# Second cross-attention: K^T and q in plain fp32, scores as two products of 32 rows

### What is the reference?

```python
def _L1_xattn_ref(q, k, v, Wq, bq, Wk, bk, Wv, bv, Wo, bo):
    N_HEADS = 16; D_K = 16            # D_MODEL 256
    def proj(x, W, bias):
        y = jnp.einsum('bsd,ed->bse', x, W) + bias
        return y.reshape(b, -1, N_HEADS, D_K).transpose(0, 2, 1, 3)
    qh, kh, vh = (proj(q, Wq, bq), proj(k, Wk, bk), proj(v, Wv, bv))
    scores = jnp.einsum('bhqd,bhkd->bhqk', qh, kh) / np.sqrt(D_K)
    attn = jax.nn.softmax(scores, axis=-1)
    ...
x = x + _L0_xattn_ref(ctx, _layernorm(x), ...)
x = x + _L0_attn_ref(_layernorm(x), ...)      # a scan and a feed-forward
x = x + _L0_ffn_ref(_layernorm(x), ...)       # 8 experts
x = x + _L1_xattn_ref(_layernorm(x), ctx_1024, ctx_1024, ...)
x = x + _L1_attn_ref(...); x = x + _L1_ffn_ref(...)
```

### Which lines change?

K^T of the second attention is stored once, in fp32 (`kT1`), by one ScalarE instruction per piece, and `k1_lo` is gone. q is stored in fp32 (`q1T`) with two masked copies in place of four split ones. A tile's scores are two fp32 products of 32 rows (two heads), one for each chunk of 512 keys. The weights are widened so that the pieces of odd key chunks come out with their halves of 64 rows swapped; the two products of one tile so stand 64 rows apart, and they write two banks of PSUM.

```diff
-GRP1 = P // (2 * D1)
+TURN = P // 2
+WK1 = P + TURN
...
         def k1_piece(n):
-            return n % 2, slice((n // 2) * 512, (n // 2 + 1) * 512), banks[n % 2]
+            ft, chunk = n % 2, n // 2
+            return ft, chunk % 2, slice(chunk * CHUNK, (chunk + 1) * CHUNK), banks[n % 2]
...
             def k1_mm(n):
-                    pe.wait_ge(sem("klo1"), 2 * (n - 1))
+                    pe.wait_ge(sem("kT1"), n - 1)
...
-                fs = slice(ft * P, (ft + 1) * P)
+                fs = slice(ft * WK1 + odd * TURN, ft * WK1 + odd * TURN + P)
...
-            def score(l, i):
...
-                for part in range(2):
-                    for c in range(S // 512):
-                        mm = pe.matmul(scores(l, i)[:, c * 512:(c + 1) * 512],
-                                       qstack[part][:, b, h:h + 2, :],
-                                       kstack[:, grp, b * S + c * 512:b * S + (c + 1) * 512],
-                                       start=(part == 0), stop=(part == 1))
+            def score1(i):
+                b, r = divmod(i, TILES // B)
+                if i % 8 == 0:
+                    pe.wait_ge(sem("kT1"), i // 2 + 4)
+                if i == 0:
+                    pe.wait_ge(sem("q1T"), 2)
+                if i >= 2:
+                    pe.wait_ge(sem("exp1"), i - 1)
+                g, x = divmod(r, 2)
+                for c in range(S // CHUNK):
+                    at = TURN * ((g + c) % 2) + 2 * D1 * x
+                    rows_ = slice(at, at + 2 * D1)
+                    mm = pe.matmul(scores(1, i)[:, c * CHUNK:(c + 1) * CHUNK], q1T[rows_, b, g],
+                                   kT1[rows_, g // 2, b * S + c * CHUNK:b * S + (c + 1) * CHUNK],
+                                   start=True, stop=True)
+                mm.then_inc(sem("score1"), 1)
...
-            def k1_hi(n):
...
-                for half in range(2):
-                    rows_ = slice(64 * half, 64 * half + 64)
-                    act.activation(kstack[rows_, 2 * ft + half, keys], bank[rows_, :], ACT.Identity,
+            def k1_up(n):
+                ft, odd, keys, bank = k1_piece(n)
+                act.wait_ge(sem("k1_mm"), n + 1)
+                act.activation(kT1[:, ft, keys], bank[:], ACT.Identity,
+                               bias=col("bk1", KT * odd + ft)).then_inc(sem("kT1"), 1)
...
-            for x in range(GRP1):
-                act.activation(q1_stack(0, x), q1_sb, ACT.Copy,
-                               scale=const("headmask")[:, x:x + 1]).then_inc(sem("q1_hi"), 1)
+            act.activation(q1_part(0), q1_sb, ACT.Copy,
+                           scale=const("headmask")[:, 0:1]).then_inc(sem("q1T"), 1)
...
-            def k1_lo(n):
-                (VectorE: low part of a piece; all 16 calls of it go)
...
-            for x in range(GRP1):
-                dve.wait_ge(sem("q1_hi"), x + 1)
-                dve.scalar_tensor_tensor(q1_stack(1, x), q1_sb, const("headmask")[:, x:x + 1],
-                                         q1_stack(0, x).bitcast(F32), ALU.mult,
-                                         ALU.subtract).then_inc(sem("q1_lo"), 1)
+            dve.wait_ge(sem("q1_sb"), 1)
+            dve.tensor_scalar(q1_part(1), q1_sb, const("headmask")[:, 1:2], None,
+                              ALU.mult).then_inc(sem("q1T"), 1)
```

More of the change, by code:

```diff
@@ L48 @@
 COLS = [("alog", KT), ("cout", KT), ("dskip", KT), ("b1", E0), ("abq", KT), ("abk", KT), ("abv", KT),
-        ("bk1", KT), ("bv1", KT), ("bq1", H1 * D1 // 64),
+        ("bk1", 2 * KT), ("bv1", KT), ("bq1", H1 * D1 // 64),
         ("qnw", 1), ("knw", 1)]
-CONSTS = [("ident", P), ("headmask", GRP1), ("pairmask", 2 * D1), ("theta0", P), ("iota", E1)]
+CONSTS = [("ident", P), ("headmask", 2), ("pairmask", 2 * D1), ("theta0", P), ("iota", E1)]
 ROOTS = ["lnA", "lnB", "rmB", "rmC", "lnC", "lnD", "lnE", "lnF"]
@@ L102, in new @@
             return place(name, shape, dt, region(4 * int(np.prod(shape[1:]))))
-        r_ctx = region(4 * 2 * KT * B * S + 4 * 4 * KT * 512)
+        wcols = (512, KT * WK1 + D)
+        r_ctx = region(4 * 2 * KT * B * S + 4 * 2 * KT * sum(wcols))
         ctx_hi = place("ctx_hi", [P, KT, B * S], F32R, r_ctx)
@@ L107, in build @@
         r_w = r_ctx + 8 * KT * B * S
-        wkv_hi = [place(f"wkv_hi{l}", [P, KT, 512], F32R, r_w + l * 8 * KT * 512) for l in range(2)]
-        wkv_lo = [place(f"wkv_lo{l}", [P, KT, 512], F32R, r_w + (2 * l + 1) * 4 * KT * 512) for l in range(2)]
+        wkv_hi = [place(f"wkv_hi{l}", [P, KT, wcols[l]], F32R, r_w + l * 8 * KT * wcols[0]) for l in range(2)]
+        wkv_lo = [place(f"wkv_lo{l}", [P, KT, wcols[l]], F32R,
+                        r_w + l * 8 * KT * wcols[0] + 4 * KT * wcols[l]) for l in range(2)]
         wgu = place("wgu", [P, E1 + 1, KT, 2 * F1], F32, r_ctx)
         watt = place("watt", [P, 4, KT, D], F32, r_ctx + 4 * (E1 + 1) * KT * 2 * F1)
-        assert ((E1 + 1) * KT * 2 * F1 + 4 * KT * D) * 4 <= 8 * KT * B * S + 16 * KT * 512
+        assert ((E1 + 1) * KT * 2 * F1 + 4 * KT * D) * 4 <= 8 * KT * B * S + 8 * KT * sum(wcols)
         wo0 = new("wo0", [P, 8, D])
@@ L117, in build @@
         kstack = place("kstack", [P, 4, B * S], F32R, r_k)
+        kT1 = place("kT1", [P, KT, B * S], F32, r_k)
         wdn = place("wdn", [P, E1 + 1, D], F32, r_k)
@@ L123, in build @@
         ctx_raw = place("ctx_raw", [P, 4, KT, CHUNK], F32, r_pt)
-        wkv_raw = [place(f"wkv_raw{l}", [P, KT, 512], F32, r_pt + 4 * 4 * KT * CHUNK + l * 4 * KT * 512)
+        wkv_raw = [place(f"wkv_raw{l}", [P, KT, wcols[l]], F32, r_pt + 4 * 4 * KT * CHUNK + l * 4 * KT * 512)
                    for l in range(2)]
@@ L133, in build @@
         wq0 = place("wq0", [P, KT, H0 * D0], F32, r_p)
-        qstack = [new(f"qstack_{x}", [P, B, H0, T], F32R) for x in ("hi", "lo")]
+        r_q = region(4 * B * H0 * T)
+        qstack = [place("qstack_hi", [P, B, H0, T], F32R, r_q), new("qstack_lo", [P, B, H0, T], F32R)]
+        q1T = place("q1T", [P, B, H1 // 4, 2, T], F32, r_q)
         rw0 = new("rw0", [P, KT, E0])
@@ L234, in build, with q1_part @@
         q1_sb = wide[:, 0:512].rearrange("p (b g t) -> p (b g) t", g=4, b=B)
-        def q1_stack(part, x):
-            return qstack[part][:].rearrange("p b (g x) t -> p (b g) x t", x=GRP1)[:, :, x]
+        def q1_part(y):
+            return q1T[:].rearrange("p b g y t -> p (b g) y t")[:, :, y]
         small = {}
@@ L383, in k1_mm @@
             def k1_mm(n):
-                ft, keys, bank = k1_piece(n)
+                ft, odd, keys, bank = k1_piece(n)
                 if n == 0:
@@ L413, in v1_mm @@
                             mm = pe.matmul(banks[2 + i % 2][:, 0:D], x[:, k, i * P:(i + 1) * P],
-                                           w[:, k, D:2 * D], start=(m == 0 and k == 0),
+                                           w[:, k, KT * WK1:KT * WK1 + D], start=(m == 0 and k == 0),
                                            stop=(m == 2 and k == KT - 1))
@@ L451, in q_turn, with score0 @@
                 mm.then_inc(sem("q_turn0"), 1)
-            def score(l, i):
+            def score0(i):
                 b, r = divmod(i, TILES // B)
-                if i == 0 and l == 0:
+                if i == 0:
                     pe.wait_ge(sem("q_lo0"), 4)
                     pe.wait_ge(sem("klo0"), NKEY)
-                if i == 1 and l == 0:
+                if i == 1:
                     pe.wait_ge(sem("klo0"), NCTX - 4)
-                if i == 8 and l == 0:
+                if i == 8:
                     pe.wait_ge(sem("klo0"), NCTX)
[L463 to L466, removed]
                 if i >= 2:
-                    pe.wait_ge(sem(f"exp{l}"), i - 1)
+                    pe.wait_ge(sem("exp0"), i - 1)
                 h = 2 * r
@@ L472, in score @@
                     for c in range(S // 512):
-                        mm = pe.matmul(scores(l, i)[:, c * 512:(c + 1) * 512],
+                        mm = pe.matmul(scores(0, i)[:, c * 512:(c + 1) * 512],
                                        qstack[part][:, b, h:h + 2, :],
@@ L476, in score @@
                                        start=(part == 0), stop=(part == 1))
-                mm.then_inc(sem(f"score{l}"), 1)
+                mm.then_inc(sem("score0"), 1)
+            def score1(i):
+                b, r = divmod(i, TILES // B)
+                if i % 8 == 0:
+                    pe.wait_ge(sem("kT1"), i // 2 + 4)
+                if i == 0:
+                    pe.wait_ge(sem("q1T"), 2)
[9 more added lines that the diff above has]
+                mm.then_inc(sem("score1"), 1)
             def p_turn(l, i):
@@ L501, in inv_spread @@
                 elif g == 0:
-                    pe.wait_ge(sem("klo1"), 16)
+                    pe.wait_ge(sem("kT1"), 8)
                 for j in range(4):
@@ L537, in attention @@
                 for i in range(TILES + 6):
-                    if i < TILES and (l == 1 or i >= 2):
-                        score(l, i)
```

(65 more changed lines are left out.)

### Where does the old version spend its time?

How to read it: one execution, slowest core, us unless ns; L and a number is a source line. 1 busy time by engine, 2 the same in 40 slices (tenths; PEclk the granted TensorE clock), 3 DMA queues, 4 the chain that set the end, 5 groups by cost and what they waited for, 6 DMA issues and landing times.

```text
span 233.1 us, 3967 instructions
## 1 busy us (share of the span) xinstructions
PE 207.5 (89%) x1482; PEld 164.2 (70%) x1482; DVE 163.9 (70%) x336; ACT 119.8 (51%) x237; POOL 30.8 (13%) x39
## 2 busy tenths in 40 slices
PE   0899979579999999999999998999999876979994
PEld 0758657457767676688877896787777754769992
DVE  2655998999757584438858879996878453376774
ACT  4556767578665665016456278886666213011120
POOL 1269945500000000010000000000000000000000
PEclk9999999799999999999999999999999999599998
DMA  6994000000000000094000000894002700000000
GB/s 201 414 403 167 0 1 4 0 0 3 0 0 3 0 0 3 0 368 174 1 0 1 3 0 0 337 430 180 3 0 54 336 0 0 0 3 0 0 3 24
DMA packets 4034, 18.16 MB, mean 78 GB/s; under 512 B 808, under 2 KB 1712, under 8 KB 2992
## 3 DMA queue, kind: packets, MB, share of 16 engines
q1 hardware_dynamic: 4016, 17.91, 19.6%
HBM read 17.78 MB, written 0.13 MB: 77 GB/s over the span
## 4 chain that ended last, share of the span: by engine, by line
PE 72%; DVE 16%; ACT 5%; issue 4%; DMA 2%; POOL 0%; SPq 0%; DVEq 0%
PE wide L473 13%; PE bank L489 12%; PE wide L561 7%; PE bank L378 7%; PE bank L523 6%; PE bank L561 6%; PE bank L530 3%; DVE kstack L996 3%; PE bank L738 3%; PE bank L396 2%; DVE nmx L1027 2%; PE bank L413 2%; PE bank L556 2%; PE wide L646 2%; PE wide L594 2%
## 5 line engine op out<-in xcount | busy, mean ns | idle before, releaser
L1027 DVE TENSOR_REDUCE nmx<-wide 128x1 f32<-128x1024 f32 x32 | 39.2, 1224 | 15.0 <-PE wide L473 14.8
L803 ACT ACTIVATE prob<-wide,nmx 128x1024 f32<-128x1024 f32 x32 | 35.7, 1116 | 8.6 <-DVE nmx L1027 8.3
L489 PE MATMUL bank<-consts,prob 128*128 128x128 f32 x256 | 33.7, 274 | 1.0 <-ACT vals L782 0.5
L489 PEld LDWEIGHTS bank<-consts,prob 128*128 128x128 f32 x256 | 29.4, 140 | 6.7 <-issue 1.2
L813 ACT ACTIVATE pt<-bank 128x512 f32<-128x512 f32 x32 | 19.1, 595 | 18.3 <-PE bank L489 18.3
L473 PE MATMUL wide<-kstack,qstack_hi 128*128 128x512 f32 x64 | 23.9, 455 | 4.8 <-DVE qstack_lo L1005 2.2
L312 POOL TENSOR_TENSOR sm<-sm,half 128x1 f32<-128x1 f32 x8 | 4.4, 554 | 155.4 <-DVE sm L941 149.1
L1054 DVE COPY pt<-bank 128x512 f32<-128x512 f32 x32 | 21.8, 681 | 4.1 <-PE bank L489 4.1
L473 PE MATMUL wide<-kstack,qstack_lo 128*128 128x512 f32 x64 | 20.5, 402 | 0.0
L561 PEld LDWEIGHTS bank<-zT,wgu 128*128 128x128 f32 x136 | 17.5, 192 | 2.0 <-issue 1.4
L561 PE MATMUL bank<-zT,wgu 128*128 128x128 f32 x136 | 18.0, 276 | 0.8 <-DVE hid L1307 0.7
(11 more groups left out here) (196 smaller groups left out, 377.2 us busy)
## 6 DMA issues: line engine op xcount, KB each, us to landing
wgu<-in_wgu SPq DMA_DIRECT2D x1, 2304.0 KB, 15.8
wdn<-in_wdn SPq DMA_DIRECT2D x1, 2176.0 KB, 7.6
w<-in_w SPq DMA_DIRECT2D x2, 1024.0 KB, 7.5
wgu<-in_wgu SPq DMA_DIRECT2D x1, 2048.0 KB, 9.3
ctx_raw<-in_ctxT SPq DMA_DIRECT2D x3, 512.0 KB, 8.0
wkv_raw<-in_wkv SPq DMA_DIRECT2D x2, 512.0 KB, 6.1
wq<-in_wq SPq DMA_DIRECT2D x1, 1024.0 KB, 7.1
wo<-in_wo SPq DMA_DIRECT2D x1, 1024.0 KB, 11.6
```

Source lines behind the costliest of these rows:

```text
L489: mm = pe.transpose(tr_ps[hf][:, j * P:(j + 1) * P], prob[:, i % 3, kt * P:(kt + 1) * P], ident)
L803: act.activation(prob[:, i % 3], scores(l, i)[:], ACT.Exp, bias=nmx[:, l, i:i + 1], accum_out=sums[:, l, i:i + 1]).then_inc(sem(f"exp{l}"), 1)
L1027: dve.tensor_reduce(nmx[:, l, i:i + 1], scores(l, i)[:], AX.X, ALU.max, negate=True).then_inc(sem(f"nmx{l}"), 1)
```

### What were the times without the change?

| what | value |
|---|---|
| time of the three runs, median | 234.35 us |
| span of the profiled execution | 233.1 us |
| TensorE busy | 207.5 us (89%) |
| VectorE busy | 163.9 us (70%) |
| ScalarE busy | 119.8 us (51%) |
| L1020 `k1_lo`, VectorE, 16 of them | 12.0 us, mean 750 ns |
| L772 `k1_hi`, ScalarE, 16 of them | 10.9 us, mean 683 ns |
| L1027 row maximum, VectorE, 32 of them | 39.2 us, mean 1224 ns |
| L1054 copy of transposes, VectorE, 32 of them | 21.8 us, mean 681 ns |

### What was predicted before the run?

TensorE was taken to bound the second attention, and steps waiting for each other the stretch ahead. Savings of 2.0, 1.1 and 1.5 us, in all 4.6 of 234.35, gave 230.0 us, range 227.8 to 236.0.

### Faster or slower?

The kernel now needs 0.66% less time.

The changed kernel takes 233.19 us (median of 14; 234.64 before): the ratio is 0.9934, with a 95% interval of 0.9912 to 0.9957, so about 1.5 us faster. In 8 of its 27 executions in this study, 3 of these 14 among them, it took 244.0 to 245.5 us, with TensorE at half its clock (0.50 granted) for some 20 us of the second attention in the two that were traced, while the 44 of the kernel before lie between 233.2 and 236.6 us; the ratio leaves these 8 out, so that the gain is that of the other executions alone, and no run shows what decides it.

The account below looks back on a forecast made before the run.

Parts of the forecast that it names:

- The 0.4 us at each of five places: Ahead of the second attention: removing k1_lo, about 0.75 us each on the chain, counted as 0.4 us per place, 2.0 us.
- as the column groups do: Values' 32 products in the second attention: 1.75 us against some 7.3 one by one, so four column groups run side by side.
- the slower outcomes that were priced: Second attention's scores: products one after another, 1.82 us, about 242; or partly overlapped, 1.4 us, near 235; chance of slower 0.21.
- the term of the attention: Inside the second attention: a tile's scores fall from 1.15 to about 1.0 us, some 1.5 us over the tiles.

### Why was the prediction right in its direction and wrong in its size?

The main cause of the small gain: the change wins 2.74 us ahead of the second attention and gives 1.31 us of it back inside, because products of 32 rows delay the weight load of the transposes that follow, 0.15 us in each of 13 tiles. The measured times are 234.64 us before and 233.19 after. With everything of the change kept but the scores done as four fp32r products of 128 rows (K^T and q stored as fp32r for it), the kernel took 0.9868 of the time before (0.992 for the changed kernel on the same chip), its transposes 0.87 us in place of 1.02 and its attention 39.13 us in place of 40.57.

- *VectorE's splitting of K^T stands on the chain ahead of the attention, and leaving it out gives 2.0 us there.* The mechanism was right, the size too high: with this work alone left out of the kernel before, the stretch ahead of the attention shrank by 1.27 us. The 0.4 us at each of five places was an estimate. Some 0.4 us more (2.74 less 1.27 and less the 1.06 of the next point) came ahead of q's matmuls from a part that the sum left out; it is most likely the one ScalarE pass over a piece in place of two, as these passes stood on the chain when only VectorE's work was left out, but no run takes that alone.
- *Two instructions for q in place of eight give 1.1 us before the first score.* Right: from the end of q's matmuls to the first row maximum 4.26 us became 3.20.
- *Products in different row groups run side by side, if they do as the column groups do.* Right: with both products put on the same 32 rows a tile's scores took 1.91 us in place of 1.06, and the kernel 246.57 us. So the slower outcomes that were priced, about 242 us with one product after the other and near 235 with scores of 1.4 us, did not come.
- *Scores fall from 1.15 to about 1.0 us a tile, and this gives 1.5 us over the tiles.* This is the step that failed, the term of the attention: the scores came close (1.06 us), but the sum took the transposes' 0.87 us as given. They became 1.02 us in 13 of the 16 tiles; all 16 together went from 14.62 to 16.47 us on the chain, 1.85 more, and the attention as a whole grew by 1.31. The scores, too, gave less than the 1.5 us: the 13 of them that stand on the chain there went from 14.26 to 13.78 us, 0.48 less. (The 1.5 does not come out of its own figures either: 0.15 us in each of 16 tiles would be 2.4.) In the first tiles, where no values' products run yet, the old scores had taken only 0.93 to 1.14 us, so that there was little to win.

That the slower transposes come from the 32 rows, and not from plain fp32 or from the other engines, is shown by two runs whose scores take the same time. With fp32 scores of 1.91 us on 32 rows, one product after the other, the transposes took 1.02 us; with fp32 scores of 1.91 us over all 128 rows they took 0.87, and the first of their weight loads stood 0.43 us ahead of the rest, under the last score product. The Trainium skill, in "TensorE: Matmul & The Clock Gate", section "The mechanism", says that a weight load is pulled ahead of running matmuls when its row groups are others or when it goes to the background buffer. The trace agrees behind products of 128 rows; behind products of 32 rows, no load of 128 rows went ahead. Why the second buffer did not serve there stays open.

With the term of the attention as it was measured, +1.3 for -1.5 us, and 2.7 us ahead of it, the forecast of 230.0 us becomes 233.0 (234.35 less 2.7 plus 1.3).

### What carries over to other kernels?

Row tiling does not only set what its own products cost: price the change of tile shape as well, in the first instruction behind it, and once for each such change. Where narrow and wide matmuls alternate in every step of a loop that TensorE bounds, a gain of a tenth of a microsecond is lost there; more narrow work in one piece, before the wide work, should pay the change less often, which no run here tried. And of work taken off a chain count only what the wait hidden under it leaves.

### What did the runs show of the hardware?

- At the start of the second attention the scores of two tiles, four products in four row groups, took 1.08 us together; the same four over all 128 rows took 3.43 us (the row below, of the run with both products over all rows), 3.2 times as much. The Trainium skill, in "TensorE: Matmul & The Clock Gate", section "Measured speedup vs the span model", has 3.07 times for four row tiles of 512 columns; the trace is close to it.

```profile
138.72 3.43 PE wide L495 x8
```

- A load of weights for 128 rows was not put ahead of running products of 32 rows, whether these ran side by side or one after the other: 0.76 us without a load, and 0.15 us more for the eight transposes behind.
- The change of shape cost 0.19 us in the other direction: in the first tiles of the attention, behind transposes of 128 rows, a tile's two fp32 products one after the other took 1.91 us on 32 rows and 1.72 over all 128. Over all 128 rows they took 1.91 us, too, in the later tiles, where they follow the values' products in column groups of 32; that this is the same price is likely, but no run takes it alone.
